# Attention plus routed FFN: the expert choice in single instructions over several chunks, the FFN tiles written out, matrix numbers read once

**Profiler page.** One profiled execution on the slowest core, in us unless ns is written; L12 is line 12 of the kernel. 1 busy time (PEld: TensorE's weight loads), 2 busy tenths in 40 slices (PEclk: granted clock), 3 DMA queues, 4 the chain that ended last, 5 costly groups with the idle time before them and its releaser, 6 DMA issues.

```text
span 502.4 us, 15060 instructions
## 1 busy us (share of the span) xinstructions
PE 465.5 (93%) x4399; PEld 407.6 (81%) x4400; DVE 393.8 (78%) x1030; ACT 327.7 (65%) x863; POOL 284.2 (57%) x463
## 2 busy tenths in 40 slices
PE   7899999999998999988587999999999999999992
PEld 4689888888886988977433999889998999999981
DVE  2679998888889899887495678778777877887861
ACT  2437777767775777765321787687777877877860
POOL 2327777777777577755536156555655555554332
PEclk7989999999999999998679899999999999999997
DMA  8664433434444444311004333343343333323210
GB/s 288 227 236 149 145 103 122 125 134 136 147 146 146 127 134 139 127 43 42 31 2 111 83 87 92 78 106 82 91 94 88 70 94 90 92 56 55 41 28 0
DMA packets 45192, 52.60 MB, mean 105 GB/s; under 512 B 25935, under 2 KB 38866, under 8 KB 42968
## 3 DMA queue, kind: packets, MB, share of 16 engines
q1 hardware_dynamic: 39192, 37.86, 25.8%
q0 software_dynamic: 4992, 12.60, 9.4%
q10 hardware_dynamic: 960, 1.57, 1.0%
HBM read 36.13 MB, written 13.51 MB: 99 GB/s over the span
## 4 chain that ended last, share of the span: by engine, by line
PE 38%; issue 22%; POOL 18%; DVE 12%; DMA 3%; POOLq 2%; ACT 1%; DVEq 1%; SPq 0%; ACTq 0%
PE ps_qk L1112 10%; POOL arena L497 6%; POOL out_rows L513 5%; POOL arena L509 5%; PE ps_o L1064 5%; PE ps_kv L1072 5%; PE ps_va L1118 4%; PE ps_o L1060 3%; PE ps_va L1100 3%; PE ps_h L1079 2%; PE ps_h L1127 2%; DMA bqk_sb<-in_bqk 2%; PE ps_k L1087 1%; PE ps_x L1136 1%; POOL arena L504 1%
## 5 line engine op out<-in xcount | busy, mean ns | idle before, releaser
L1195 PE MATMUL ps_o<-w,arena 128*128 x936 | 108.8, 273 | 3.3 <-DVE arena L1017 1.6
L1195 PEld LDWEIGHTS ps_o<-w,arena 128*128 128x128 f16 x936 | 88.5, 98 | 17.3 <-issue 6.4
L988 DVE COPY w<-w 128x2048 f16 x78 | 61.2, 784 | 31.7 <-PE ps_va L1183 16.3
L620 ACT ACTIVATE arena<-ps_qk,arena 128x128 f32<-128x128 f32 x156 | 44.5, 368 | 49.0 <-PE ps_qk L1183 49.0
L1112 PE MATMUL ps_qk<-arena,wqkv_sb 128*128 128x128 f32 x512 | 64.7, 281 | 0.1
L509 POOL TENSOR_TENSOR arena<-arena 128x256 f32<-128x256 f32 x39 | 28.1, 720 | 63.6 <-DVE arena L1021 63.6
L1112 PEld LDWEIGHTS ps_qk<-arena,wqkv_sb 128*128 128x128 f32 x512 | 62.0, 198 | 1.1 <-DMA bqk_sb<-in_bqk 1.1
L1183 PE MATMUL ps_qk<-arena,w 128*128 128x128 f16 x936 | 59.3, 220 | 3.4 <-DMA arena<-arena 3.4
L513 POOL DMA_INDIRECT out_rows<-arena,slot_token x39 | 42.2, 1081 | 34.0 <-POOL arena L509 32.0
L1183 PEld LDWEIGHTS ps_qk<-arena,w 128*128 128x128 f16 x936 | 55.8, 98 | 5.2 <-issue 4.3
L1183 PE MATMUL ps_va<-arena,w 128*128 128x128 f16 x936 | 59.6, 221 | 0.0
(11 more groups left out here) (174 smaller groups left out, 910.8 us busy)
## 6 DMA issues: line engine op xcount, KB each, us to landing
w<-in_w_raw SPq DMA_DIRECT2D x16, 1024.0 KB, 5.3
token_rows<-arena SPq DMA_DIRECT2D x64, 128.0 KB, 1.9
arena<-in_x SPq DMA_DIRECT2D x32, 128.0 KB, 2.1
b_sb<-in_b2b SPq DMA_DIRECT2D x1, 1024.0 KB, 6.0
w<-in_wmod ACTq DMA_DIRECT2D x1, 768.0 KB, 9.2
wqkv_sb<-in_wqkv SPq DMA_DIRECT2D x1, 768.0 KB, 8.3
mod_rows_sb<-mod_rows SPq DMA_DIRECT2D x1, 768.0 KB, 4.4
arena<-token_rows,slot_token POOLq DMA_INDIRECT x39, 3.7
```

The lines of the kernel that those rows point to most:

```text
L620: last = act.activation(hid[:, f, :], bank[("qk", "va")[h]][:, (f % 4) * P:(f % 4 + 1) * P], ACT.Relu, bias=consts_now[:, r, f:f + 1], sca ...
L988: dve.tensor_copy(now[:, :, i * F // 2:(i + 1) * F // 2], of[:, :, i * F // 2:(i + 1) * F // 2]).then_inc(s_w1, 1)
L1195: last = pe.matmul(bank["o"][:, 0:D], hid_parts[:, r % 2, b, f, :], w[:, bass.ds(m + 1, 1), a, f * D:(f + 1) * D].rearrange("p a d -> p (a ...
```

**Timings so far.**

| | us |
|---|---|
| median of 3 runs | 505.88 (503.32 to 508.87) |
| the profiled execution, its time | 504.26 |
| its span | 502.4 |
| PE busy in the span | 465.5 (93%) |
| VectorE busy | 393.8 (78%) |
| ScalarE busy | 327.7 (65%) |
| GpSimd busy | 284.2 (57%) |
| PE busy from 370 to 410 us | 39.57 of 40.00, granted clock 1.00 |
| one `choose` instruction, 8 chunks wide (L798, L799, L803, L804) | 0.22, 0.23, 0.22, 0.44 |

**Task.**

```python
x  # (2, 2048, 256), fp32
mod = (silu(c) @ wmod).reshape(2, 6, 1, 256)      # sa, ca, ga, sb, cb, gb
h = layernorm(x) * (1 + ca) + sa
q, k, v = relu(h @ Wq.T + bq), relu(h @ Wk.T + bk), h @ Wv.T + bv
# for each t:  s = gamma*s + k_t v_t^T;  z = gamma*z + k_t
#              y_t = (q_t s) / (q_t . z + EPS)
x = x + ga * y
h = layernorm(x) * (1 + cb) + sb
logits = h @ Wr.T + br                            # 8 experts
e = argmax(logits)                                # one expert a token
x = x + gb * (relu(h @ W1[e].T + b1[e]) @ W2[e].T + b2[e])   # 256 -> 1024 -> 256
```

**Modification.**

- `choose` does one of its five instructions a call. Three batches of eight chunks are chosen, one instruction a chunk, ahead of L859 of chunks 8 to 12, 16 to 20 and 24 to 28; each waits for the instruction before it. Before, there was one call of 16 chunks (at chunk 16) and one of 8 (at chunk 24). The last eight chunks are chosen behind the stage, as before.
- The FFN tiles are written out on TensorE, ScalarE and VectorE: the range of looped passes is empty.
- VectorE reads a tile's matrix number once and keeps the register for L1017, TensorE reads that of the next tile in the middle of a tile's second product.

```diff
--- before.py
+++ after.py
@@ -112,8 +112,7 @@
 
 ATT = (B, -3, (4, 13), 18)
 ATT_S = (B, -3, (4, 4), 18)
-FFN = (8, -1, (1, 4), 4)
-FFN_S = (8, -1, (1, 1), 4)
+FFN = (8, -1, (1, 1), 4)
 MAX, HI, LO = 0, 1, 2
 PIECES, STAGES = 4, 4
 
@@ -514,7 +513,7 @@
                                             done_rows[:, r % 4, :], None, bounds_check=NTOK - 1,
                                             oob_is_err=False).then_inc(s_out[n % 4], 16)
 
-            slots(pool, *FFN_S, slot)
+            slots(pool, *FFN, slot)
             for r in range(4):
                 pool.wait_ge(s_out[r], 16 * ((NT + 3 - r) // 4))
 
@@ -786,23 +785,32 @@
 
             hops = [0]
 
-            def hop(ins):
+            def mark(ins):
                 hops[0] += 1
                 ins.then_inc(s_route, 1)
+
+            def hop(ins):
+                mark(ins)
                 dve.wait_ge(s_route, hops[0])
 
-            def choose(a, b):
-
-                dve.wait_ge(s_lgr, b)
-                shape = [P, b - a, NE]
-                hop(dve.tensor_reduce(top[:, a:b], logits[:, a:b], AX_X, ALU.max))
-                hop(dve.tensor_tensor(hot[:, a:b], logits[:, a:b], top[:, a:b].unsqueeze(2).to_broadcast(shape),
-                                      ALU.is_equal))
-                hop(dve.tensor_tensor(hot[:, a:b], hot[:, a:b], con("weight8").unsqueeze(1).to_broadcast(shape),
-                                      ALU.mult))
-                hop(dve.tensor_reduce(best[:, a:b], hot[:, a:b], AX_X, ALU.max))
-                return dve.tensor_tensor(chosen_ne[:, a:b], hot[:, a:b], best[:, a:b].unsqueeze(2).to_broadcast(shape),
-                                         ALU.is_equal)
+            def choose(a, b, i):
+
+                if i == 0:
+                    dve.wait_ge(s_lgr, b)
+                dve.wait_ge(s_route, hops[0])
+                wide = [P, b - a, NE]
+                if i == 0:
+                    return dve.tensor_reduce(top[:, a:b], logits[:, a:b], AX_X, ALU.max)
+                if i == 1:
+                    return dve.tensor_tensor(hot[:, a:b], logits[:, a:b],
+                                             top[:, a:b].unsqueeze(2).to_broadcast(wide), ALU.is_equal)
+                if i == 2:
+                    return dve.tensor_tensor(hot[:, a:b], hot[:, a:b],
+                                             con("weight8").unsqueeze(1).to_broadcast(wide), ALU.mult)
+                if i == 3:
+                    return dve.tensor_reduce(best[:, a:b], hot[:, a:b], AX_X, ALU.max)
+                return dve.tensor_tensor(chosen_ne[:, a:b], hot[:, a:b],
+                                         best[:, a:b].unsqueeze(2).to_broadcast(wide), ALU.is_equal)
 
             def slot(k, u):
 
@@ -853,8 +861,9 @@
                     dve.bn_aggr(mv2[:, r, :], st2[:, r, :]).then_inc(s_mv2, 1)
                 if it := att_item(k, u, LOGIT):
                     n, g, r = it
-                    if n in (16, 24):
-                        choose(n - 16 if n == 16 else 16, n)
+                    batch = n // 8 * 8
+                    if batch >= 8 and n % 8 < 5:
+                        mark(choose(batch - 8, batch, n % 8))
                     dve.wait_ge(s_lg, n + 1)
                     dve.tensor_tensor(logits[:, n, :], wide_bank(n)[:, D:D + NE], br_sb[:], ALU.add).then_inc(s_lgr, 1)
                 if it := att_item(k, u, PROJ):
@@ -904,7 +913,9 @@
             tile_f = scratch[:, 2016:2016 + NT]
             token_f = scratch[:, 2056:2056 + NT]
 
-            choose(24, NCH).then_inc(s_chosen, 1)
+            for i in range(4):
+                mark(choose(24, NCH, i))
+            choose(24, NCH, 4).then_inc(s_chosen, 1)
             for b in range(B):
                 dve.wait_ge(s_sx[b], 16 * (NCH // B))
                 dve.wait_ge(s_sh[b], 16 * (NCH // B))
@@ -976,6 +987,8 @@
                 dve.tensor_tensor(hid_parts[:, r % 2, 1, 4 * h:4 * h + 4, :], hid[:, 4 * h:4 * h + 4, :],
                                   hid_parts[:, r % 2, 0, 4 * h:4 * h + 4, :], ALU.subtract).then_inc(s_hlo, 1)
 
+            matrix_of = {}
+
             def last_tile(it):
                 return isinstance(it[0], int) and it[0] == NT - 1
 
@@ -991,7 +1004,7 @@
             def slot(k, u):
                 if it := ffn_item(k, u, -1):
                     alone(dve, (s_hp, 2 * it[0] - 1))
-                    m = dve.value_load(tile_matrix[0:1, bass.ds(it[0], 1)], min_val=0, max_val=NM - 2)
+                    m = matrix_of[it[0]] = dve.value_load(tile_matrix[0:1, it[0]:it[0] + 1], min_val=0, max_val=NM - 2)
                     copy_w1(m, it[0], 0)
                     dve.wait_ge(s_gpart, it[0] + 1)
                     dve.scalar_tensor_tensor(gate_now[:, it[2] % 4, :], gate_b[:, 1, :], slot_late[:, bass.ds(it[0], 1)],
@@ -1012,7 +1025,7 @@
 
                     n, g, r = it
                     alone(dve, (s_out[r % 4], 16 * (2 * g + r // 4)), (s_y, n + 1))
-                    m = dve.value_load(tile_matrix[0:1, bass.ds(n, 1)], min_val=0, max_val=NM - 2)
+                    m = matrix_of[n]
                     b2_of = b2_sb[:].rearrange("p e (a d) -> p (e a) d", a=2)[:, bass.ds(m, 2), :]
                     dve.scalar_tensor_tensor(done_rows[:, r % 4, :], bank["o"][:, 0:D], consts_now[:, r, FK:FK + 1],
                                              b2_of.rearrange("p a d -> p (a d)"), ALU.mult, ALU.add).then_inc(s_ys, 1)
@@ -1167,6 +1180,7 @@
             pe.wait_ge(s_wlo, NM)
 
             parts = ((0, 0), (0, 1), (1, 0))
+            matrix_of = {0: pe.value_load(tile_matrix[0:1, 0:1], min_val=0, max_val=NM - 2)}
 
             def slot(k, u):
                 if it := ffn_item(k, u, 0):
@@ -1187,10 +1201,12 @@
                 if it := ffn_item(k, u, 1):
 
                     n, g, r = it
-                    m = pe.value_load(tile_matrix[0:1, bass.ds(n, 1)], min_val=0, max_val=NM - 2)
                     pe.wait_ge(s_hlo, 2 * n + 2)
                     need(pe, s_ys, 2 * n - 1)
+                    m = matrix_of[n]
                     for f in range(FK):
+                        if f == FK // 2 and n + 1 < NT:
+                            matrix_of[n + 1] = pe.value_load(tile_matrix[0:1, n + 1:n + 2], min_val=0, max_val=NM - 2)
                         for q, (a, b) in enumerate(parts):
                             last = pe.matmul(bank["o"][:, 0:D], hid_parts[:, r % 2, b, f, :],
                                              w[:, bass.ds(m + 1, 1), a, f * D:(f + 1) * D].rearrange("p a d -> p (a d)"),
```

**Predicted.** The FFN stage was taken as bound by TensorE's matmuls, with TensorE also stopped twice by the choice in the attention stage. Sum: 505.9 - 4.7 - 0.8 - 2.2 = 498.2 us, range 494.5 to 502.5.

**Outcome.** The edit saved 2.4% of the run time.

| | before | after |
|---|---|---|
| median, us | 506.07 (502.8 to 510.14, 10 executions) | 493.64 (492.5 to 501.0, 10 executions) |
| ratio after/before | | 0.976, 95% interval 0.972 to 0.981 |
| the profiled execution, its time | 504.26 | 497.36 |
| its span | 502.4 | 495.6 |

The account below looks back on a forecast made before the run.

Parts of the forecast that it names:

- reading the matrix number early adds little of its own: FFN tiles: an early read of the matrix number brings little, as written-out tiles that read it late show no gap.
- 0.20 us a tile: Looped FFN tiles, ahead of the second product: gaps for registers, counts and matrix number; writing out saves 24 x 0.20 = 4.7 us.
- 5.5 had been booked on it: FFN stage written out: 4.7 us from the looped tiles' gaps and 0.8 us from entering the loop.
- The 0.8 us booked on the entry of the loop: Entering the FFN loop takes 6.63 us for one tile, 1.3 too many; 0.8 goes, as a late transpose may stay.
- the two stops: Attention stage: TensorE waits 2.29 us behind the 16-wide choice and 1.4 behind the 8-wide one; spreading the choice removes 3.7.
- The charge: Attention chunks: fifteen choice instructions of 0.22 to 0.44 us on VectorE, which has little idle time, cost 1.5 us.
- The way to no gain: Late written-out stream costs 4 us for 4.7, choice instructions 6 for 3.7: about 507.5 us; within 1% had 0.20.

**Why the prediction was wrong.**

The forecast was right in direction and too small: 7.7 us against 12.4 (506.07 to 493.64, ratio 0.976, interval 0.972 to 0.981).

**The main cause: when the matrix number is read.** The step that failed is "reading the matrix number early adds little of its own". With everything else of the change in place and only the numbers read as before, the kernel took 499.74 us: about the 498.2 that had been forecast for the whole change. The early reads bring the other 6.1 us by the medians, 6.5 by the ratios to the kernel before (0.989 against 0.976, interval 2.6 to 10.4). The spread choice alone has the same 0.989, so writing out the tiles added nothing to it that can be measured while the numbers were read late. With only VectorE's second read put back the kernel took 497.51 us (0.987), with only TensorE's late read put back 496.22 (0.986). Each of the two costs time, 5.5 and 5.1 us by the ratios, give or take 3; how the 6.5 us split between them is open.

- On TensorE the read of one number from SBUF took 0.30 us at best, 0.44 in the middle and up to 0.76 in the kernel before. It stood ahead of the second product, and where it was long the queue of matmuls ran dry: 5.50 us a tile in place of 5.30. Half a tile ahead, no read took over 0.31 us, and only tile 0 had a gap at the read, 0.25 us.
- A long late read went with a read of the same tensor by VectorE at the same time. In the seven traces with TensorE's read late, the 161 reads that met one of VectorE's took 0.48 us in the middle and their tiles 5.46 us in the mean; the 98 that met none took 0.30, and their tiles 5.34. What sets whether the two meet was not tested.
- On VectorE the second read stood between the end of the second product and the instruction that empties its bank. In the last two tiles nothing hides that: 0.6 us each, 1.2 us of the span (16.35 to 15.17).
- These make 4.0 of the 6.1 us by the traces. Where the other 2 are was not settled: the changed kernel's usual executions (492 to 494) are shorter than both that were traced (497.36 and 495.79), and the traced execution with the numbers read as before was its kernel's fastest (497.53).

**The gap was put down to the wrong thing.** The forecast read 0.20 us a tile as what a loop pass has to work out (registers, counts, addresses, the number), because the tiles that were written out and read late showed none. But those were the first seven tiles of one execution, and the same trace has a written-out tile with the gap: tile 32, behind the loop, took 5.54 us, with a read of 0.62 that met VectorE's. Either change could remove the gaps. With the loop kept and only TensorE's read moved ahead, 37 tiles took 197.57 us, as in the changed kernel (197.46). With the tiles written out and the reads left late they took 196.55 us in one trace, where 5 of 37 reads met VectorE's, and 200.27 in another, where 27 did; looped and late they took 201.06 to 202.45. So writing out bought anything from 0.8 to 5.9 us of the traced tiles, by whether the reads met, and 2.3 us of the time when it was the only change (ratio 0.996, interval 0.3 to 4.2), where 5.5 had been booked on it. The early read takes the meeting off the path. The 5.0 us that the tiles gained was forecast nearly to size (5.5), but for the wrong reason, and the share of VectorE was missed. The 0.8 us booked on the entry of the loop was one execution's as well: tile 7 took 6.63 us there, 0.68 of it idle behind a transpose, and 5.42 in three other traces with the loop.

The Trainium skill (Runtime: NRT & Kernel Launch, Instruction fetch mechanics) says that a taken branch out of the fetched pages stalls the engine and that kernels therefore prefer to be unrolled. Here what stood at the starts of passes was small: with the number read early inside the loop, the three tiles there took 5.73, 5.57 and 5.55 us in place of 5.30, 0.95 in all, part of it behind a transpose. Whether the rest is such a stall no run shows.

**The choice was underpriced, by less.** Forecast were 2.2 us: 3.7 for the two stops, less 1.5 for the fifteen instructions. The charge was sound: the stops gave 2.3 and 1.6 us in the traces, and the other chunks together grew by 1.5. But the last chunk shrank too, from 7.5 to 6.2 us, so that the stage gained 3.7. That 1.3 went with the clock and not with the stops of the choice: over the end of the last chunk before, the granted clock was 0.50 from 236.1 to 239.5 us, and the same four matmuls took 1.90 us where they took 1.03 after, at 1.00. With the spread choice alone the kernel took 500.4 us, 5.2 less than before (interval by the ratio 2.3 to 9.4, which holds the forecast's 3.7 but not its 2.2). The surplus over 2.2 has one visible source more: in one execution the 2.29 us stop was followed by 3.4 us at half the granted clock, which cost 1.3 us. That it weighs in the median was not shown: with the stops filled by idle matmuls the kernel took 502.5 us, against 503.77 without, within the uncertainty.

**The way to no gain didn't come.** It held that a written-out stream would arrive late, with 1.3 us lost every eight tiles. In the changed kernel 37 tiles ran at 5.30 us with two exceptions, one at the very start (5.72) and one behind a transpose (0.94 more).

**One trace of each was taken for the kernel.** The traces differ by 6.8 us, the medians by 12.4. Between executions the start of the FFN stage differs by 2.4 us (10.4 to 12.8 from the end of routing to its first matmul, by how long the first tile's transpose takes), and the kernel before spreads over 7 us.

**What to carry to other kernels.**

A value that an engine's sequencer reads from memory belongs well ahead of the instruction that uses it, above all on the engine that sets the pace, and one that is needed twice is kept in its register. Look for such reads by their line in the trace: they don't count as busy and appear only as "issue" idle of a few tenths of a us on the next instruction. Before a loop is blamed for such gaps, move the read inside the loop, and look in the trace for what another engine does in the same tenths of a microsecond; and a few undisturbed tiles of one execution are no proof that a wait costs nothing.

**What the runs showed of the hardware.**

- One register's read from SBUF on TensorE takes 0.30 us when undisturbed. With a read of the same tensor by VectorE in flight it took 0.48 us in the middle of 161 reads, and 0.79 at most. VectorE's first read was long in other places (0.60 to 0.78 us in the middle in five traces, against 0.32 in the kernel before); in the changed kernel it was 0.62 with no read of TensorE's in flight at all, so what holds it up there is something else, which no run shows. The Trainium skill (DMA: Bandwidth & Descriptors, Latency and other measured facts) states a floor of about 600 ns for a `tensor_load`; the 296 ns of these traces is below it, and the measurement decides.
- A tile without gaps, 48 matmuls of 128 columns and 24 of 256, takes 5.30 us at a granted clock of 1.00 (2.4 GHz). The Trainium skill (TensorE: Matmul & The Clock Gate, "Wait — 56ns, not 53.3ns?") gives columns divided by 2.4 GHz plus about 2.5 ns a matmul, which as an estimate makes 48 x 55.8 + 24 x 109.2 ns = 5.30 us; the trace agrees.
- A stop of 2.29 us of TensorE left its granted clock at 1.00 in one execution and was followed by 3.4 us at 0.50 in another, at the same place of nearly the same program.
